# Transposes read from the score tile in place, evictions moved to ScalarE, and waits named per buffer, in an attention and ternary-FFN kernel

**Trace summary.** One profiled execution on the slowest core, in us unless ns is written; L12 is line 12 of the kernel. 1 busy time (PEld: TensorE's weight loads), 2 busy tenths in 40 slices (PEclk: granted clock), 3 DMA queues, 4 the chain that ended last, 5 costly groups with the idle time before them and its releaser, 6 DMA issues.

```text
span 8701.6 us, 44072 instructions; the slowest of 8 cores (8672.0 to 8701.6 us)
## 1 busy us (share of the span) xinstructions
PE 3184.1 (37%) x11893; PEld 1463.9 (17%) x11893; DVE 2527.7 (29%) x3498; ACT 454.5 (5%) x763; POOL 134.8 (2%) x261
## 2 busy tenths in 40 slices
PE   3455555451000002655555711124232241431672
PEld 1111121110000001334510100012121120210230
DVE  2111111113222222010000266651634518158005
ACT  1000000000000000000011000000000000000000
POOL 0000000000000000000000000000000000000000
PEclk8666666665555555755577555556555565665785
DMA  4222222231222221112211200002021120210312
GB/s 122 82 85 83 85 79 78 81 114 54 78 74 76 80 79 59 68 53 70 78 39 35 97 20 20 24 22 65 10 51 32 29 58 5 61 27 5 84 39 78
DMA packets 482889, 516.97 MB, mean 59 GB/s; under 512 B 379341, under 2 KB 380045, under 8 KB 466079
## 3 DMA queue, kind: packets, MB, share of 16 engines
q1 hardware_dynamic: 452796, 391.60, 15.5%
q0 software_dynamic: 29856, 122.54, 4.5%
HBM read 443.48 MB, written 69.47 MB: 59 GB/s over the span
## 4 chain that ended last, share of the span: by engine, by line
PE 32%; DMA 30%; DVE 25%; issue 7%; ACT 3%; DVEq 1%; SPq 0%; ACTq 0%; POOLq 0%; POOL 0%
DMA arenab<-wup_int 7%; DMA arena<-wupT 6%; DMA arena<-wdownT 5%; PE pb L1416 5%; DVE arena L1237 5%; PE pb L914 3%; PE pb L1605 3%; DMA arena<-wv 3%; DVE arena L1234 3%; DVE arenab L445 2%; DVE arena L440 2%; DVE arena L1474 2%; PE pb L880 2%; DVE arena L417 2%; PE pb L1007 2%
## 5 line engine op out<-in xcount | busy, mean ns | idle before, releaser
L1416 PE MATMUL pb<-arenab 128*128 128x256 bf16 (+1 forms) x2048 | 457.2, 416 | 619.2 <-DMA arenab<-wup_int 619.2
L811 PE MATMUL pb<-arena 128*128 128x128 f32 x160 | 71.4, 446 | 1171.4 <-DVE arenab L445 1066.8
L507 PE MATMUL pb<-arena 128*1 128x512 f32 x512 | 362.4, 866 | 215.2 <-DMA arena<-x_full 122.7
L1237 DVE TENSOR_TENSOR arena<-arena 128x2048 f32<-128x2048 f32 (+3 forms) x126 | 423.0, 3357 | 22.1 <-DVE arena L1234 22.1
L1416 PEld LDWEIGHTS pb<-arenab 128*128 128x128 bf16 x2048 | 285.6, 144 | 790.3 <-issue 672.4
L1547 PE MATMUL pb<-arena 128*128 128x128 f32 x288 | 86.8, 403 | 905.4 <-DVE arena L1243 897.5
L440 DVE TENSOR_TENSOR arena<-arena 128x1024 f32<-128x1024 f32 x128 | 156.8, 1225 | 775.3 <-DMA arena<-wupT 398.0
L914 PE MATMUL pb<-arena 128*128 128x44 f32 (+1 forms) x1536 | 284.6, 364 | 165.8 <-DMA arena<-wv 165.8
L548 PE MATMUL pb<-arenab 128*128 128x104 bf16 x256 | 93.7, 366 | 652.3 <-DVE arenab L533 652.3
L1605 PE MATMUL pb<-arenab 128*128 128x512 bf16 (+1 forms) x1536 | 275.5, 335 | 134.1 <-DMA arenab<-wdn_int 119.6
L417 DVE TENSOR_REDUCE arena<-arena 128x1 f32<-128x1024 f32 x128 | 156.2, 1220 | 570.2 <-DMA arena<-wdownT 293.4
(11 more groups left out here) (186 smaller groups left out, 3959.5 us busy)
## 6 DMA issues: line engine op xcount, KB each, us to landing
arena<-x_full POOLq DMA_DIRECT2D x128, 512.0 KB, 4.6
arena<-wupT SPq DMA_DIRECT2D x128, 512.0 KB, 3.6
arena<-wdownT SPq DMA_DIRECT2D x128, 512.0 KB, 3.7
arenab<-wup_int SPq DMA_DIRECT2D x128, 512.0 KB, 4.3
arena<-wv SPq DMA_DIRECT2D x48, 1024.0 KB, 5.0
arena<-xtm POOLq DMA_DIRECT2D x17, 1024.0 KB, 5.3
wup_int<-arenab SPq DMA_DIRECT2D x64, 256.0 KB, 2.5
wdn_int<-arenab SPq DMA_DIRECT2D x64, 256.0 KB, 2.0
```

Of the source, the lines that this page charges most:

```text
L507: te.matmul(pb[2 * hb + ns][0:1, 0:512], onesc[:, 0:1], cx[par][:, ns * 512:(ns + 1) * 512], start=(tt < 2), stop=(tt >= 126)),
L1237: E("vector", lambda ve: ve.tensor_tensor(w_ap, w_ap, t_ap, AX.add), wait=[(c_ve, None)], inc=[c_ve])
L1416: o4=o4, n4=n4: te.matmul(pb[b][:, 0:n4], wsl[par][:, kk * 128:(kk + 1) * 128], xqfm[:, kk * T + o4: kk * T + o4 + n4], start=(kk == 0), s ...
```

**Starting point.**

- time, median of 3 runs: 8701.92 us (8689.41 to 8705.24)
- time of the profiled execution: 8703.16 us
- span of its slowest core: 8701.6 us (cores: 8672.0 to 8701.6)
- busy PE, weight loads: 3184.1 us (37%), 1463.9 us (17%)
- busy VectorE (DVE), ScalarE (ACT), GpSimd (POOL): 2527.7 us (29%), 454.5 us (5%), 134.8 us (2%)
- chain of waits, share by engine: PE 32%, DMA 30%, DVE 25%, issue 7%, ACT 3%
- DMA: 516.97 MB, mean 59 GB/s

**Task.**

```python
x = L0_attn_hidden_states                         # [1, 8192, 2048] float32
x = _layernorm(x + attn(x, wq, bq, wk, bk, wv, bv, wo, bo), axis=-1)
x = _layernorm(x + ffn(x, w_up, w_down), axis=-1)

# attn: 16 heads of 128; mask (i % 10 == 0) & (j >= i) & (j < i + 10)
scores = jnp.einsum('bhqd,bhkd->bhqk', q, k) / math.sqrt(HEAD_DIM) * mask
ctx = jnp.einsum('bhqk,bhkd->bhqd', jax.nn.softmax(scores, axis=-1), v)

# ffn
def weight_quant(w):
    scale = jnp.clip(jnp.mean(jnp.abs(w)), EPS, None)
    return jnp.clip(jnp.round(w / scale), -1.0, 1.0) * scale
def hbitlinear(x, w, bits):
    xq = act_quant(fwht(x), bits)                 # per-token absmax, 8 bits
    return jnp.einsum('bsd,fd->bsf', xq, weight_quant(w))
h = jnp.square(jax.nn.relu(hbitlinear(x, w_up, 8)))
out = hbitlinear(h, w_down, 8)
```

**Patch.** In the second stage, windows whose rows start at partition 0, 32 or 64 are transposed straight from the score tile, with an 11 x 11 piece of the identity; the fourth of each four still goes through the staging tile, of which 11 partitions are now read. Four PSUM banks are used in turn, each transpose waiting for the eviction of its bank. In the layer-norm and feed-forward stages five kinds of PSUM evictions go from VectorE to ScalarE, and later steps wait for ScalarE as well: the rounding copy of the split, the Hadamard results of both stages, and the transposed quantised values of both stages. The load of a parked block waits for the store of that block, instead of all stores, and each such store for the one before it from the same buffer.

```diff
--- before.py
+++ after.py
@@ -796,27 +796,40 @@
               wait=[(c_te, None)], inc=[c_ve])
         a16_ve = c_ve.val
 
-        prev_tr = 0
+        ek_ev = {b_: a16_ve for b_ in range(4)}
         for h in range(NH):
             for wdx in range(NW):
                 wb, wq = wdx // 4, wdx % 4
-                E("scalar", lambda se, h=h, wb=wb, wq=wq: se.activation(
-                    stg[0:RPW, :],
-                    swide[32 * wq:32 * wq + RPW,
-                          wb * 2048 + h * 128: wb * 2048 + (h + 1) * 128],
-                    ACT.Copy),
-                  wait=([(c_ve, epp_ve)] if (h + wdx) == 0
-                        else [(c_te, prev_tr)]),
-                  inc=[c_se])
-                E("tensor", lambda te: te.transpose(
-                    pb[2][0:128, 0:128], stg[0:128, :], ident_f[:, :]),
-                  wait=[(c_se, None), (c_ve, None)], inc=[c_te])
-                prev_tr = c_te.val
-                E("vector", lambda ve, h=h, wdx=wdx: ve.tensor_copy(
+                bk = (h * NW + wdx) % 4
+                if wq == 3:
+                    E("scalar", lambda se, wb=wb, h=h: se.activation(
+                        stg[0:RPW, :],
+                        swide[96:96 + RPW,
+                              wb * 2048 + h * 128:
+                              wb * 2048 + (h + 1) * 128],
+                        ACT.Copy),
+                      wait=[(c_ve, epp_ve), (c_te, None)], inc=[c_se])
+                    E("tensor", lambda te, bk=bk: te.transpose(
+                        pb[bk][0:128, 0:RPW], stg[0:RPW, :],
+                        ident_f[0:RPW, 0:RPW]),
+                      wait=[(c_se, None), (c_ve, ek_ev[bk])], inc=[c_te])
+                else:
+                    E("tensor", lambda te, wb=wb, wq=wq, h=h, bk=bk:
+                      te.transpose(
+                          pb[bk][0:128, 0:RPW],
+                          swide[32 * wq:32 * wq + RPW,
+                                wb * 2048 + h * 128:
+                                wb * 2048 + (h + 1) * 128],
+                          ident_f[32 * wq:32 * wq + RPW,
+                                  32 * wq:32 * wq + RPW]),
+                      wait=[(c_ve, max(epp_ve, ek_ev[bk]))], inc=[c_te])
+                tv = c_te.val
+                E("vector", lambda ve, h=h, wdx=wdx, bk=bk: ve.tensor_copy(
                     ekm[:, (wdx * NH + h) * RPW:
                         (wdx * NH + h) * RPW + RPW],
-                    pb[2][0:128, 0:RPW]),
-                  wait=[(c_te, prev_tr)], inc=[c_ve])
+                    pb[bk][0:128, 0:RPW]),
+                  wait=[(c_te, tv)], inc=[c_ve])
+                ek_ev[bk] = c_ve.val
             for wi_ in range(8 * h, 8 * h + 8):
                 emit_w2(wi_, thr_ve)
         wpark_ctr = stream_ctr("wp")
@@ -1124,7 +1137,9 @@
                 zb_ev.append(c_ve.val)
             bs_te[par] = c_te.val
             zs_ve[par] = c_ve.val
-            st(z_park[si], zsub[par][:, :], wait=[(c_ve, zs_ve[par])],
+            st(z_park[si], zsub[par][:, :],
+               wait=[(c_ve, zs_ve[par]),
+                     (stream_ctr(f"zp{par}"), None)],
                stream=f"zp{par}")
             if debug and "d_z" in dbg:
                 st(dbg["d_z"][si], zsub[par][:, :],
@@ -1250,8 +1265,8 @@
             par = si % 2
             r0, rn = SUBS[si]
             vz, vzv = ld(zld[par][:, :], z_park[si], q="gpsimd",
-                         wait=[(stream_ctr("zp0"), None),
-                               (stream_ctr("zp1"), None), (c_ve, None)],
+                         wait=[(stream_ctr(f"zp{par}"), 16 * (si // 2 + 1)),
+                               (c_ve, None)],
                          stream=f"zl{par}")
             zin = zld[par][0:rn, :]
             prev_w = [(vz, vzv), (c_ve, None), (c_se, None)]
@@ -1274,17 +1289,17 @@
                     y1s[0:128, cc * 128:(cc + 1) * 128], ident_f[:, :]),
                   wait=bw + [(c_ve, y1_ve)], inc=[c_te])
                 tv = c_te.val
-                E("vector", lambda ve, cc=cc, b=b: ve.tensor_copy(
+                E("scalar", lambda se, cc=cc, b=b: se.activation(
                     pfm_h[:, cc * 128:(cc + 1) * 128],
-                    pb[b][0:128, 0:128]),
-                  wait=[(c_te, tv)], inc=[c_ve])
+                    pb[b][0:128, 0:128], ACT.Copy),
+                  wait=[(c_te, tv)], inc=[c_se])
                 E("vector", lambda ve, cc=cc, b=b:
                   ve.scalar_tensor_tensor(
                       pfm_l[:, cc * 128:(cc + 1) * 128],
                       pb[b][0:128, 0:128], 1.0,
                       pfm_h[:, cc * 128:(cc + 1) * 128],
                       AX.bypass, AX.subtract),
-                  wait=[(c_ve, None)], inc=[c_ve])
+                  wait=[(c_se, None)], inc=[c_ve])
                 bank_done(b)
             pfm_ve = c_ve.val
             ga_ev = []
@@ -1300,17 +1315,19 @@
                                    (4 * g + j + 1) * 128],
                               hh4_b[:, j * 512:(j + 1) * 512],
                               start=(n_mm == 0), stop=(n_mm == 7)),
-                          wait=(bw + [(c_ve, pfm_ve)] if n_mm == 0 else ()),
+                          wait=(bw + [(c_ve, pfm_ve), (c_se, None)]
+                                if n_mm == 0 else ()),
                           inc=([c_te] if n_mm == 7 else []))
                         n_mm += 1
                 mmv = c_te.val
-                E("vector", lambda ve, g=g, b=b, rn=rn: ve.tensor_copy(
-                    g1a[0:rn, g * 512:(g + 1) * 512], pb[b][0:rn, 0:512]),
-                  wait=[(c_te, mmv)], inc=[c_ve])
-                bank_done(b)
+                E("scalar", lambda se, g=g, b=b, rn=rn: se.activation(
+                    g1a[0:rn, g * 512:(g + 1) * 512], pb[b][0:rn, 0:512],
+                    ACT.Copy),
+                  wait=[(c_te, mmv)], inc=[c_se])
+                bank_done(b, (c_se, c_se.val))
             E("vector", lambda ve, rn=rn: ve.tensor_tensor(
                 g1b[0:rn, 0:512], g1a[0:rn, 0:512], g1a[0:rn, 512:1024],
-                AX.add), wait=[(c_ve, None)], inc=[c_ve])
+                AX.add), wait=[(c_ve, None), (c_se, None)], inc=[c_ve])
             E("vector", lambda ve, rn=rn: ve.tensor_tensor(
                 g1b[0:rn, 512:1024], g1a[0:rn, 0:512], g1a[0:rn, 512:1024],
                 AX.subtract), inc=[c_ve])
...
@@ -1367,11 +1384,11 @@
                     g1b[0:128, cc * 128:(cc + 1) * 128], ident_f[:, :]),
                   wait=bw + [(c_ve, xqtm_ve)], inc=[c_te])
                 tv = c_te.val
-                E("vector", lambda ve, cc=cc, b=b, r0=r0, rn=rn:
-                  ve.tensor_copy(xqfm[:, cc * T + r0: cc * T + r0 + rn],
-                                 pb[b][0:128, 0:rn]),
-                  wait=[(c_te, tv)], inc=[c_ve])
-                bank_done(b)
+                E("scalar", lambda se, cc=cc, b=b, r0=r0, rn=rn:
+                  se.activation(xqfm[:, cc * T + r0: cc * T + r0 + rn],
+                                pb[b][0:128, 0:rn], ACT.Copy),
+                  wait=[(c_te, tv)], inc=[c_se])
+                bank_done(b, (c_se, c_se.val))
             xq_evs.append(c_ve.val)
         xq_ve = c_ve.val
         dstore("d_xq", xqfm[:, :].bitcast(F32)[:, 0:NCH * T // 2],
...
@@ -1553,17 +1571,17 @@
                          if fcc == 0 else []),
                       inc=[c_te])
                     tv = c_te.val
-                    E("vector", lambda ve, fcc=fcc, b=b, rn=rn, hpar=hpar:
-                      ve.tensor_copy(
+                    E("scalar", lambda se, fcc=fcc, b=b, rn=rn, hpar=hpar:
+                      se.activation(
                           hqst[hpar][:, fcc * 128:fcc * 128 + rn],
-                          pb[b][0:128, 0:rn]),
-                      wait=[(c_te, tv)], inc=[c_ve])
-                    bank_done(b)
+                          pb[b][0:128, 0:rn], ACT.Copy),
+                      wait=[(c_te, tv)], inc=[c_se])
+                    bank_done(b, (c_se, c_se.val))
                 E("sync", lambda e, r0=r0, rn=rn, hpar=hpar: e.dma_start(
                     out=hq_park[:, :, r0:r0 + rn].transpose([1, 0, 2]),
                     in_=hqst[hpar][:, :]
                     .rearrange("p (f c) -> p f c", c=128)[:, :, 0:rn]),
-                  wait=[(c_ve, None)],
+                  wait=[(c_ve, None), (c_se, None)],
                   inc=[stream_ctr(f"hqp{hpar}")], incn=16)
             h2_ve["v"] = c_ve.val
         hq_done = c_ve.val
```

More of the change, by code:

```diff
@@ L1339, in build_program @@
                 apply_absolute_value=True),
-              wait=[(c_ve, g1_ve)], inc=[c_ve])
+              wait=[(c_ve, g1_ve), (c_se, None)], inc=[c_ve])
             E("vector", lambda ve, rn=rn: ve.tensor_scalar(
@@ L1467, in build_program @@
                     mmv = c_te.val
[L1468 to L1471, removed]
-                    bank_done(b)
+                    E("scalar", lambda se, g=g, b=b, rn=rn:
```

(9 more changed lines are left out.)

**Forecast.** The prediction took three stretches to be bound by chains of hand-overs on one core, not by any engine's throughput. Its terms, 125 + 60 + 42 - 20 = 207 us saved, gave 8495 us, range 8445 to 8555.

**Outcome.** The kernel now needs 2.7% less time.

| | before | after |
|---|---|---|
| time, median | 8700.83 us (8689.41 to 8746.23, 10 runs) | 8468.62 us (8460.39 to 8519.78, 9 runs) |
| ratio after to before | | 0.9733, 95% interval 0.9713 to 0.9753 |
| span of the profiled execution | 8701.6 us | 8459.2 us |
| busy VectorE, ScalarE | 2527.7, 454.5 us | 2289.8, 634.0 us |

The kernel became 232 us faster; 207 were forecast. The trace divides this by stage. A stage ends where the first instruction of the next one starts (the softmax stage where its last copy out of PSUM starts); each figure is the median of the eight cores of one profiled execution.

A forecast was written before the change was run, and what follows sets the result against it.

The forecast's parts named there:

- The head transposes: Ternary-weight stage: ten transposes cost 8.8 us between weight steps, sixteen times; 1 us would remain, saving 125 us.
- The split in the layer norm: Layer-norm stage: rounding copy on ScalarE runs beside VectorE's subtraction; 14.5 us per block becomes 7.8, saving 60 us.
- The load hidden at the block's end: Layer-norm block's end: next load waits for VectorE alone, starts ahead of the last sixteen evictions; 42 us saved.
- The eight 512-column evictions per block: Evictions moved to ScalarE; claimed to wait on TensorE either way, so to change nothing.
- The 128-column evictions on ScalarE: Some 430 evictions, sixteen and thirty-two per block, pace the transposes; 0.05 us more each, about 20 us lost.
- The way to a slower end: Short ScalarE PSUM evictions cost over three times 0.258 us, adding some 300 us: about 8835 us; chance of slower 0.02.

**Why the prediction was nearly right.**

The forecast of 8495 us (8445 to 8555) came from a sum of 207 us; the kernel took 8468.62 us against 8700.83, 232 us less (ratio 0.9733, 0.9713 to 0.9753). The main cause is that two chains of hand-overs became shorter: the head transposes between the weight steps (116 us) and the layer-norm blocks (85 us, net of a wait that the forecast left out and that cost 31 us). No engine had been busy for more than 37% of the span.

*The head transposes, forecast 125 us: right.* The forecast said that ten of them add 8.8 us between two weight steps, since copy, transpose and eviction take turns through one buffer and one bank, and that 1 us of it would remain. In the mean over all cores the weight step after ten transposes starts 18.3 us after the last one in the kernel before and 10.2 us in the changed kernel; without transposes between them two steps start 9.1 and 9.2 us apart. So 9.2 us became 1.0. With the transposes changed alone the kernel took 8585.21 us, ratio 0.987 (0.9852 to 0.9889); the weight store to the next load went from 11.5 to 3.1 us where ten transposes lie between, and the stage shrank by 106 us there, 116 in the full change (two profiles of the kernel before differ by 12 us in this stage). Reading in place and the four banks each bring a part of the gain, and only both bring all of it. With one bank in place of four the gap was 7.5 us and the stage 62 us longer than in the changed kernel; with four banks, but all ten through the staging copy, 5.9 us and 31 us longer. In one point the forecast's picture was not what the trace shows: in the kernel before, the eviction ran beside the copy for the next transpose, and a turn of 1.16 us was transpose, copy and their hand-overs. So long as the copy stayed, four banks did not shorten the turn beyond the shorter transpose (0.95 us), but they let the first evictions come at once; with the copy gone and one bank, the eviction came into the turn (0.74 us). What the shorter transpose (0.25 us against 0.45) brings by itself was not run; by these numbers it is an estimated 2 us at most of the 8.4 that a gap lost. Nor was the transposes' narrower wait, for the eviction of their bank and no longer for all VectorE work, run apart from the banks.

*The split in the layer norm, forecast 60 us: right.* Rounding copy and subtraction now run side by side; the stretch from the first transpose to the first Hadamard matmul fell from 14.53 to 7.61 us in the mean of the nine blocks of one core, 62 us. No run moved the copy alone; on that core the stretch was 7.6 us in all five kernels with the copy on ScalarE and 14.5 us in the three without.

*The load hidden at the block's end, forecast 42 us: right in mechanism, somewhat low.* The forecast said that the load of the next parked block, which waits for VectorE alone, would start ahead of the last sixteen evictions. The block's end, from the first of its last transposes to the next block's first operation, fell from 12.84 to 6.64 us, 50 us over eight blocks. VectorE's idle time there did not shrink from 5.89 us to a hop, as the forecast put it; it became 6.73 us, since VectorE has no evictions left to do, and the hop is the 0.16 us from the last eviction's end to the next block's first operation. With the load made to wait for the ScalarE evictions as well, the block's end was 12.62 us again, the stage grew by 52 us and the kernel took 8524.01 us, so the early start is what brought the gain.

*The eight 512-column evictions per block (four in the layer norm), forecast at nothing: the step that was wrong.* The forecast held that they wait on TensorE either way. In the layer norm the diff adds a wait for ScalarE's counter as it stands when each group is emitted, which after the first group includes the eviction of the group before. This wait is the term that the forecast left out. So four groups that had run in one piece wait for each other, and the stretch from the first Hadamard matmul to the first butterfly grew from 10.57 to 13.56 us, 27 us in all. With the wait narrowed to the split it took 9.87 us, the stage 773.8 instead of 804.5 us, and the kernel 8435.19 us (ratio 0.9693, 0.9674 to 0.9712). The Trainium skill, in "Perfetto Trace Analysis", section on optimizing tensor performance, says that independent groups should rotate through banks so that one's evacuation overlaps the next one's matmuls; the trace agrees, in that the rotation was there and the wait undid it. In the up-projection stage the same evictions moved without such a wait, and there the stretch from a block's first Hadamard matmul to its first butterfly went from 16.9 to 16.6 us.

*The 128-column evictions on ScalarE, forecast as 20 us lost: wrong in sign.* It was estimated that one costs 0.05 us more than on VectorE. It takes 278 ns against 292, and sixteen in a row 5.82 us against 6.21. In the up-projection stage, where 288 of the 432 lie, the stretch from a block's first of 32 transposes to its last eviction fell from 12.89 to 12.06 us, 7.5 us of the 11 by which the stage became shorter; no run moved these evictions alone. The way to a slower end that the forecast feared, evictions of three times 0.258 us, did not come about.

*What the sum did not have.* The scores and context stages, without changed code, took 14 and 8 us less in the changed kernel. A second profile of the kernel before showed them at their old length, so a chance difference of one run is unlikely, but what links them to the change stays open. By the medians these 22 us are nearly the whole of the 25 us that the kernel gained beyond the forecast. The two mis-sized terms, 27 us lost on the Hadamard groups and some 30 us better than forecast on the evictions (11 us gained in the up-projection stage in place of 20 lost), about cancel; the sum was lucky there.

**What to carry to other kernels.**

In a chain of small hand-overs, count what one turn costs, look which step releases the next one, and ask which could run ahead. Here more banks left the turn at 0.95 us while the copy stood in it, and without the copy one bank left it at 0.74 us, because each transpose then waited for an eviction. When an eviction moves to another engine, read again every wait that means "all that engine has done so far": one such wait gained 50 us here by leaving an engine out (the load), and another lost 31 us by taking too much in (the matmul groups).

**What the runs showed of the hardware.**

In some blocks the wait between matmul groups cost more than its gaps. In the tables by stretch (columns: the stretch, its length, busy time of PE, PEld, DVE, ACT and POOL, granted TensorE clock, DMA share, GB/s), a stretch of the second group of the kernel before:

```profile
5193.30:5195.30 2.00, 2.00 (x9) 0.85 (x8) 0.67 (x1) 0.00 (x0) 0.00 (x0) 0.79 0.00 0
```

and the second and third group of the changed kernel (core 5):

```profile
5018.42:5022.00 3.58, 3.54 (x8) 1.02 (x8) 0.00 (x0) 0.00 (x0) 0.00 (x0) 0.53 0.00 0
5022.85:5024.80 1.95, 1.89 (x8) 0.68 (x8) 0.00 (x0) 0.00 (x0) 0.00 (x0) 1.00 0.00 0
```

A granted clock of 0.5 is 1.2 GHz and 1.0 is 2.4 GHz. In the kernel before, whose matmuls followed each other without a pause, the 2.00 us shown of the second group had a mean clock of 0.79, between the two. In this block of the changed kernel the second group came after a pause of 0.89 us, stayed near 1.2 GHz and took 3.54 us, and only the third ran at 2.4 GHz, in 1.89 us. The stretch grew by 4.1 us here (10.36 to 14.48): three pauses of 0.89 us make 2.7 of it, and the matmuls' longer busy time (10.89 us against 9.32) another 1.6. The pause alone does not decide this. In five of the nine blocks of this core the second group took 1.89 us after the same pause, and the stretch 12.7 to 12.8 us; in the other four it took 3.5 to 3.6 us, and the stretch 14.5.
